# Second attention of a four-layer kernel on eight cores: heads in 32-row strips, queries on partitions

### What is the reference?

```
def _L1_attn_ref(x, wq, wk, wv, wo):      # DIM 256, 32 heads, 8 key heads, HEAD_DIM 8
    q, k, v = heads(x @ wq), heads(x @ wk), heads(x @ wv)
    q, k = _apply_rope(q, cos, sin), _apply_rope(k, cos, sin)
    k, v = repeat(k, 4, axis=1), repeat(v, 4, axis=1)
    scores = einsum('bhqd,bhkd->bhqk', q, k) / HEAD_DIM ** 0.5
    probs = softmax(where(causal, scores, -inf), axis=-1)
    return einsum('bhqk,bhkd->bhqd', probs, v).transpose(0, 2, 1, 3).reshape(b, s, DIM) @ wo

x = x + _layernorm(_L0_attn_ref(_layernorm(x), ...))   # 16 heads of 128
x = x + _layernorm(_L0_ffn_ref(_layernorm(x), ...))    # 704 wide, ternary weights
x = x + _layernorm(_L1_attn_ref(_layernorm(x), ...))
x = x + _layernorm(_L1_ffn_ref(_layernorm(x), ...))    # 1024 wide, silu
```

### What does the change do?

- Preparation: after the rotation tables are multiplied in (one VectorE product of 128 rows instead of two of 64 and a sum), TensorE multiplies by a matrix of 0, 1 and -1 that sums the two halves and lays each key head's 8 rows three times into a strip of 32 partitions of its own, with both signs. ScalarE takes the fp16 high part, VectorE one scaled difference; the results are `q4` and `k4`. The matrix and small helpers are made once, in the new class `Spread`, at the start of the kernel. The masked copies of the queries (`chosen`) are gone.
- Products of S and X read 32 rows (a group's strip) instead of 97; the mask product reads 32 rows too. X is split into two jobs by halves, and the jobs S of other groups stand between them.
- The context has the probabilities as weights (128 queries) and 9 columns of values and ones moving, one accumulation per query tile; the result has the queries on partitions. The strips, the transposes, the copies through `o_sb` and the sums of `outputs` are gone; `finish` divides.
- The output projection turns eight tiles of 64 columns and has 12 products of 64 rows for each of its two token tiles instead of 6 of 128 rows.

```diff
+        spread = Spread(c)
...
+                    following.spread_rows(pe, 0)
                     turn_pairs(pe, 1, f_scaled, f_lo, f_turned)
                     pe.wait_ge(f_lo, GRP * CHUNKS)
                     following.project(pe, 2)
                     following.project(pe, 3)
+                    following.spread_rows(pe, 1)
                     pe.wait_ge(e_added, NT)
                     following.values(pe, 0)
                     following.values(pe, 1)
+                    following.spread_rows(pe, 2)
+                    following.spread_rows(pe, 3)
...
+                    following.rotate(dve, 1)
                     low_pairs(dve, 1, in_chunk, f_hi, f_lo)
-                    following.rotate(dve, 1)
-                    following.low_keys(dve, 0)
+                    following.stack(dve, 0)
                     following.rotate(dve, 2)
-                    following.low_queries(dve, 0)
-                    following.stack_queries(dve, 0, 0)
+                    following.stack(dve, 1)
                     following.rotate(dve, 3)
-                    following.rope_sum(dve, 3)
-                    following.low_keys(dve, 1)
-                    following.low_queries(dve, 1)
-                    following.stack_queries(dve, 1, 0)
-                    following.stack_queries(dve, 1, 1)
-                    following.first_chosen(dve)
+                    following.stack(dve, 2)
+                    following.stack(dve, 3)
+                    following.prepared(dve)
...
+class Spread:
...
+    def vector(self, dve):
+
+        ident = self.c.ident
+        by_row = ident[:, :].rearrange("p (s a d) -> p s a d", s=STRIPS, d=HD1)
+        half = P // 2
+        dve.memset(self.to[:, :, :, :], 0.0).then_inc(self.made, 1)
+        dve.tensor_tensor(self.both[:, :, :, :].rearrange("p i s d -> p (i s d)"), ident[:, 0:half], ident[:, half:P], ALU.add).then_inc(self.made, 1)
+        dve.tensor_reduce(self.turn[:, :], ident[:, :].rearrange("p (s r) -> p r s", s=STRIPS), AX.X, ALU.add).then_inc(self.made, 1)
+        for n in range(2):
+            dve.tensor_reduce(self.low[:, n:n + 1], by_row[:, :, 1 + n, :], AX.XY, ALU.add).then_inc(self.made, 1)
+        dve.tensor_reduce(self.one[:, :], ident[:, 3 * HD1:P:OWN], AX.X, ALU.add).then_inc(self.made, 1)
+        dve.wait_ge(self.made, 6)
+        for n in range(2):
+            rows = self.to[:, n, :, :].rearrange("p i (s a d) -> p i s a d", s=STRIPS, d=HD1)
+            for a in range(3):
+                sign = 1.0 if a == 1 + n else -1.0
+                dve.tensor_scalar(rows[:, :, :, a, :], self.both[:, :, :, :], sign, None, ALU.mult).then_inc(self.made, 1)
+        dve.tensor_copy(self.edge[:, :].rearrange("p (j r) -> p j r", r=OWN),
+                        self.turn[:, :].unsqueeze(1).broadcast_to([P, P // OWN, OWN])).then_inc(self.made, 1)
...
-        terms = [(k, w, a) for w, a in ((0, 0), (1, 0), (0, 1)) for k in range(KT)]
-        pe.wait_ge(self.at_hi, 1)
-        for j in range(NO):
-            for n, (k, w, a) in enumerate(terms):
-                if j == 0 and n == 2 * KT:
-                    pe.wait_ge(self.at_lo, 1)
-                last = pe.matmul(self.y[:, j, :], (c.xT_hi, c.xT_lo)[a][:, k, j * P:(j + 1) * P],
-                                 self.wo_part[w][:, k, :], start=(n == 0), stop=(n == len(terms) - 1))
+        terms = [(j, w, a) for w, a in ((0, 0), (1, 0), (0, 1)) for j in range(self.J)]
+        for h in range(NO):
+            pe.wait_ge(self.at_hi, h + 1)
+            for n, (j, w, a) in enumerate(terms):
+                if n == 2 * self.J:
+                    pe.wait_ge(self.at_lo, h + 1)
+                last = pe.matmul(self.y[:, h, :], self.part[a][:, j, h * P:(h + 1) * P],
+                                 self.wo_part[w][:, j, :], start=(n == 0), stop=(n == len(terms) - 1))
...
-        self.q3 = sb("q3", [self.MAX_ROW, G1 // STRIPS, S], F16)
-        self.qd = sb("qd", [self.MAX_ROW + 1, G1, S], F16)
-        self.k2 = sb("k2", [self.MAX_ROW + 1, G1 // STRIPS, S], F16)
-        self.vg = sb("vg", [P, TB, G1, self.R])
+        self.q4 = sb("q4", [P, G1 // STRIPS, S], F16)
+        self.k4 = sb("k4", [P, G1 // STRIPS, S], F16)
+        self.vg = sb("vg", [P, TB, G1, self.ONE + 1])
+        self.att = sb("att", [P, TB, self.ROWS])
...
+    def spread_rows(self, pe, m):
+
+        n = int(self.JOBS[m][0] == "q")
+        pe.wait_ge(self.turned, m + 1)
+        for i in range(G1 // STRIPS):
+            wait(pe, self.stacked, 2 * (m - 1) + i + 1)
+            pe.matmul(self.spread_bank(i), self.spread.to[:, n, i, :], self.product[:, m, :], start=True, stop=True).then_inc(self.spread_made, 1)
...
+            act.wait_ge(self.spread_made, 2 * m + i + 1)
+            wait(act, self.stacked, 2 * (m - 1) + i + 1)
+            if self.JOBS[m][0] == "k":
+                act.activation(self.high_rows[:, i, :], self.spread_bank(i), ACT.Identity, bias=self.spread.one[:, 0:1]).then_inc(self.high_done, 1)
+            else:
+                act.activation(self.high_rows[:, i, :], self.spread_bank(i), ACT.Copy).then_inc(self.high_done, 1)
...
+    def stack(self, dve, m):
+
+        name, h = self.JOBS[m]
+        n = int(name == "q")
         for i in range(G1 // STRIPS):
+            dve.wait_ge(self.high_done, 2 * m + i + 1)
+            dve.scalar_tensor_tensor(out=in_place((self.k4, self.q4)[n][:, i, :], h), in0=in_order(self.spread_bank(i)),
+                                     scalar=self.spread.low[:, n:n + 1], in1=in_order(self.high_rows[:, i, :]),
+                                     op0=ALU.mult, op1=ALU.subtract).then_inc(self.stacked, 1)
...
-        SC = [[(0, 0, P), (2, 0, 3 * P)], [(3, 0, BANK)], [(1, 0, 2 * P), (5, BANK, 6 * P)], [(4, 0, BANK)], [(5, 0, BANK)],
-              [(4, BANK, 5 * P), (6, BANK, 7 * P)], [(6, 0, BANK)], [(7, 0, BANK)], [(7, BANK, S)]]
-        NS, HALF = len(SC), TB // 2
-
-
-        PLACES = {"X": range(TB), "S": [-10, -10, -9.75, -9.25, -7.75, -7, -6.25, -6, -4.25], "M": [-3], "C": [6.25, 9.75], "O": [12, 17.25]}
+        o_inv = sb("o_inv", [P, 2, TB])
+
+
+        SC = [(0, 0, 0, P), (0, 2, 0, 3 * P), (1, 3, 0, BANK), (2, 1, 0, 2 * P), (2, 5, BANK, 6 * P), (3, 4, 0, BANK), (4, 5, 0, BANK),
+              (5, 4, BANK, 5 * P), (5, 6, BANK, 7 * P), (6, 6, 0, BANK), (7, 7, 0, BANK), (8, 7, BANK, S)]
+        NS, HALF = 1 + SC[-1][0], TB // 2
+        LAST_OF_SLOT = {piece[0]: n for n, piece in enumerate(SC)}
+        XP = [(kt, half) for kt in range(TB) for half in ((1, 0) if kt < HALF else (1,))]
+
+
+        PLACES = {"X": [kt + 0.3 * (kt < HALF and half == 0) for kt, half in XP],
+                  "S": [-14.4 + 0.95 * slot + 0.4 * (LAST_OF_SLOT[slot] == n and SC[n - 1][0] == slot) for n, (slot, _, _, _) in enumerate(SC)],
+                  "M": [-3.8], "C": [t + 2.6 for t in range(TB)], "F": [10.5]}
         PLAN = sorted(((kind, g, i) for g in range(G1) for kind in PLACES for i in range(len(PLACES[kind]))),
-                      key=lambda job: TB * job[1] + PLACES[job[0]][job[2]])
-        WORK = [job for job in PLAN if job[0] in "SMO"]
...
+        def strip(g):
+            return slice(g % STRIPS * R, (g % STRIPS + 1) * R)
+
+        def outputs(g):
+            return c.psum[:, 6 + g % 2, 0:TB * (ONE + 1)].rearrange("p (t m) -> p t m", t=TB)
...
-                    if i == 0 and g in (2, 3):
-                        pe.wait_ge(early_chosen, g - 1)
-                    if i == 0:
-                        wait(pe, q_chosen, g - STRIPS + 1)
-                    for t, a, e in SC[i]:
-                        edge = e == (t + 1) * P
-                        last = pe.matmul(to[:, col:col + e - a], qd[:, g, t * P:(t + 1) * P], k2[:, g // STRIPS, a:e], start=True, stop=not edge)
-                        col += e - a
-                        if edge:
-                            last = pe.matmul(to[:, col - P:col], c.ident_b[:, :], c.mask_scan, start=False, stop=True)
-                    last.then_inc(s_made, 1)
+                    slot, t, a, e = SC[i]
+                    again = i > 0 and SC[i - 1][0] == slot
+                    to, col = work(("S", g, slot)), SC[i - 1][3] - SC[i - 1][2] if again else 0
+                    if not again:
+                        work_free(("S", g, slot))
+                    masked = e == (t + 1) * P
+                    last = pe.matmul(to[:, col:col + e - a], q4[strip(g), g // STRIPS, t * P:(t + 1) * P], k4[strip(g), g // STRIPS, a:e],
+                                     start=True, stop=not masked)
+                    if masked:
+                        last = pe.matmul(to[:, col + e - a - P:col + e - a], edge[strip(g), :], c.mask_scan[strip(g), :], start=False, stop=True)
+                    if LAST_OF_SLOT[slot] == i:
+                        last.then_inc(s_made, 1)
...
-                def scores(g, kt):
-
+                def scores(g, i):
+
+                    kt, half = XP[i]
                     n = TB * g + kt
```

(134 more changed lines are left out.)

209 lines of the change are left out of this document (72 added, 137 removed).

### Where does the old version spend its time?

One profiled execution on the slowest core, in us unless ns is written; L12 is line 12 of the kernel. 1 busy time (PEld: TensorE's weight loads), 2 busy tenths in 40 slices (PEclk: granted clock), 3 DMA queues, 4 the chain that ended last, 5 costly groups with the idle time before them and its releaser, 6 DMA issues. The chain is left out here.

```text
span 611.7 us, 14209 instructions; the slowest of 8 cores (607.4 to 611.7 us)
## 1 busy us (share of the span) xinstructions
PE 556.0 (91%) x5303; PEld 390.2 (64%) x5303; DVE 495.8 (81%) x984; ACT 401.4 (66%) x761; POOL 377.3 (62%) x295
## 2 busy tenths in 40 slices
PE   5988999999999999999999999858987489999796
PEld 4645777776777776776776777644675244443495
DVE  4877898899998889999999998977688777675255
ACT  4377888887878788788788778428445236565332
POOL 0779789788778778878878754039425442990010
PEclk9999999999999999999999999968997769999899
DMA  7559999899899899799798787814000032000000
GB/s 203 162 112 200 204 197 218 162 177 175 156 173 186 142 166 195 139 166 198 138 172 172 134 154 135 147 36 99 1 1 10 9 115 93 1 2 1 1 1 18
DMA packets 168821, 72.94 MB, mean 119 GB/s; under 512 B 155617, under 2 KB 161330, under 8 KB 168754
## 3 DMA queue, kind: packets, MB, share of 16 engines
q1 hardware_dynamic: 168754, 72.04, 61.1%
HBM read 18.00 MB, written 0.26 MB: 30 GB/s over the span
## 5 line engine op out<-in xcount | busy, mean ns | idle before, releaser
L931 ACT ACTIVATE psum<-psum,a_nmax 128x256 f32<-128x256 f32 (+7 forms) x128 | 91.3, 714 | 12.2 <-DVE a_nmax L1099 11.6
L610 POOL TENSOR_TENSOR a_swp<-a_swp,a_sin 128x512 f32<-128x512 f32 x60 | 76.2, 1270 | 37.1 <-DMA a_swp<-a_lin 37.1
L1099 DVE TENSOR_REDUCE a_nmax<-psum 128x1 f32<-128x256 f32 (+7 forms) x128 | 93.0, 748 | 4.1 <-PE psum L768 4.0
L615 POOL TENSOR_TENSOR a_rope<-a_swp,a_cosd 128x512 f32<-128x512 f32 x60 | 76.0, 1267 | 4.7
L2127 ACT ACTIVATE a_prob<-psum 128x1024 f32<-128x1024 f32 (+3 forms) x64 | 39.3, 652 | 39.6 <-PE psum L2086 22.0
L767 PE MATMUL psum<-a_k_hi,a_q_hi 128*128 128x256 f16 (+1 forms) x192 | 62.5, 326 | 2.6 <-POOL a_q_lo L622 1.6
L1039 DVE SCALAR_TENSOR_TENSOR a_cosd<-psum,a_head_bias,a_cos 128x512 f32<-128x512 f32 x62 | 46.2, 746 | 23.0 <-ACT a_lin L875 16.3
L2163 DVE TENSOR_REDUCE a_mx<-psum 128x1 f32<-128x512 f32 (+3 forms) x96 | 47.8, 552 | 19.3 <-PE psum L2065 14.9
L767 PE MATMUL psum<-a_k_lo,a_q_hi 128*128 128x256 f16 (+1 forms) x192 | 62.5, 326 | 0.0
L767 PE MATMUL psum<-a_k_hi,a_q_lo 128*128 128x256 f16 (+1 forms) x192 | 61.7, 326 | 0.0
L875 ACT ACTIVATE a_lin<-psum,a_head_bias 128x512 f32<-128x512 f32 x60 | 41.1, 687 | 22.2 <-PE psum L698 22.1
(11 more groups left out here) (284 smaller groups left out, 1734.8 us busy)
## 6 DMA issues: line engine op xcount, KB each, us to landing
a_swp<-a_lin SPq DMA_DIRECT2D x60, 256.0 KB, 3.8
a_w_raw<-in_L_attn_Wqkv_dram SPq DMA_DIRECT2D x16, 384.0 KB, 5.6
a_wo_raw<-in_L_attn_Wo_dram SPq DMA_DIRECT2D x1, 2048.0 KB
f_raw<-in_L_ffn_w_dram SPq DMA_DIRECT2D x4, 352.0 KB, 5.0
x<-in_x_dram SPq DMA_DIRECT2D x2, 512.0 KB, 7.1
a_rope_tab<-in_rope_dram SPq DMA_DIRECT2D x2, 512.0 KB, 8.1
f_raw<-in_L_ffn_w_gate_dram SPq DMA_DIRECT2D x2, 512.0 KB, 4.9
f_raw<-in_L_ffn_w_up_dram SPq DMA_DIRECT2D x2, 512.0 KB, 4.3
```

Of the source, the lines that this page charges most:

```text
L610: pool.tensor_tensor(swapped_rows, swapped_rows, sin[:, i % 2 * BANK:(i % 2 + 1) * BANK], ALU.mult).then_inc(sin_done[i], 1)
L615: pool.tensor_tensor(turned_rows, swapped_rows, times_cos, ALU.add).then_inc(rope_ready[i], 1)
L931: last = act.activation(slot(g)[:, at:at + n], slot(g)[:, at:at + n], ACT.Exp, bias=nmax[:, b, p:p + 1], accum_out=rowsum[:, b, p:p + 1])
L1099: last = dve.tensor_reduce(nmax[:, u % 2, p:p + 1], slot(g)[:, at:at + n], AX.X, ALU.max, negate=True)
```

### How long did it take before?

| | before |
|---|---|
| median of 3 runs | 612.72 us (612.17 to 613.54) |
| profiled execution | 613.51 us, span 611.7 us |
| TensorE busy | 556.0 us (91%) |
| VectorE busy | 495.8 us (81%) |
| ScalarE busy | 401.4 us (66%) |
| GpSimd busy | 377.3 us (62%) |
| spans of the eight cores | 607.4 to 611.7 us |

### Faster or slower?

Run time went up by 19.3%.

| | before | after |
|---|---|---|
| median, same chip | 613.13 us (612.17 to 614.2, 4 runs) | 730.7 us (729.04 to 736.18, 4 runs) |
| ratio after to before | | 1.193, interval 1.187 to 1.200 |
| spans of the eight cores | 607.4 to 611.7 us | 719.5 to 728.9 us |
| mean granted clock of the cores | 0.960 to 0.974 | 0.837 to 0.849 |

The change costs 117.6 us. In some executions the cores of one half of a chip (0 to 3 or 4 to 7) run several per cent longer than the others at a lower granted clock, whatever the kernel; where that happened in an experiment, its time is read on the cores or in the execution without it.

What follows compares the result with a forecast made beforehand. TensorE was taken to set the pace: plus 1.7 us of work a group less 1.2 of waits, net plus 0.5, over eight groups plus 4; preparation minus 1.5, projection and drain cancelling. Forecast 615 us, range 602 to 629.

Steps and rivals of the forecast that it cites:

- the price of TensorE's work: Second attention, each group: minus 1.6 (overlap), minus 2.9 and 1.0, plus 7.2, giving plus 1.7 us of TensorE work.
- A falling clock: Way further up: TensorE's clock falls in the sparse context, towards 630 us; no chance of its own given.
- The context's price: Second attention: 72 fp32 instructions a group at about 0.10 us each make 7.2 us, replacing 2.9 us a group.
- The overlap of strips: Scores, 4.8 us a group: two groups' products side by side win two thirds of a half, leaving 3.0 to 3.3 us.
- The waits: Second attention: the 1.7 us a group lost in waits should shrink by about 1.2, as context follows each exponential.
- Preparation: Preparation of the second attention: loses many small copies but gains eight fp32 products, minus 1.5 us.
- projection: Output projection after the attention: twice the products, set against a shorter drain, plus and minus 0.5 us.

### Why was the prediction wrong: TensorE's clock, more than its work, set the time?

The forecast was 615 us (602 to 629), the kernel took 730.7 us against 613.13 before. The step that failed is the price of TensorE's work: the sum took every product at full clock, where 512 columns take 0.22 us and a context instruction 0.10 us. A falling clock stood beside the sum as a risk, priced at 630 us. The size of the change was wrong by a factor of more than fifty (2.3 us forecast, 117.6 measured). That the kernel got slower was forecast with a chance of 0.52 against 0.39 for faster, little better than a toss.

The change replaced dense TensorE products by thin ones: scores that read 32 rows instead of 97, and a context of 576 fp32 instructions that load 128 columns of weights and stream 9. Under these the granted clock stood at the half level, 1.2 GHz, from 490 to about 700 us, while TensorE was busy 158.4 of the 160 us between 520 and 680.

**Main cause, shown.** With the changed kernel's products and weight loads kept in number, but scores reading 128 rows and context products streaming 63 columns, the clock was 1.0, a group (one key head with its four query heads) took 13.44 us instead of 24.02, and the kernel 641.9 us, 29.6 over the kernel before on the same chip. Some 88 of the 118 us went with the half clock; the kernel with denser products has no overlap of strips, so this is the clock's share as near as the runs give it. Neither repair is enough by itself: with the wide context products alone the clock stayed at 0.5 and a group took 24.76 us, with 128 rows alone it was 0.5 again and 24.29 us (720.0 us in all). Thin scores are enough to hold it down with little of the context: with 7 of 9 context products left out and scores from 32 rows it was 0.5 (12.07 us a group), and the same with 128 rows had 1.0 (7.60 us). In the kernel before, 32 rows in the scores alone, at the same columns, cost 35.6 us by a clock swinging between its two levels. Entering the attention at full clock doesn't help: dense filler brought it to 1.0, and 8 us after the filler ended it was back at 0.5.

Two things stay open. With the row count the values in the products changed, and the alternation of 32-row products with 128-row ones came and went; no run has 32-row products without that alternation, so which of the two pulls the clock down isn't shown. And dense products spread among the context jobs of the changed kernel, its computation untouched, were not measured.

The Trainium skill, "TensorE: Matmul & The Clock Gate", section "What's actually happening", says that the gate is set by how busy the array has been of late, with a half level for an idle one and the full 2.4 GHz for a busy one. The two levels agree with this trace (0.5 and 1.0). If busy is read as the profile's busy share, the rest doesn't: the profile counts TensorE busy 99 per cent of the time from 520 to 680 us, at 0.5. The measurement decides: here the granted clock fell as products read fewer rows and streamed fewer columns, and the busy share doesn't show that.

**The clock as a risk, under-sized.** The prediction named a falling clock in the sparse context as the way up, and priced it at 630 us. From its own terms the price was legible: all TensorE work of a group, some 10.3 us by its terms, doubles, so eight groups cost about 80 us more. Its range ended at 629 us. It also looked for the cause in the context alone; 32-row scores had no share in it.

**The context's price, near at full clock.** 0.10 us an instruction had been read from a three-column product in another stage. At full clock it measured 0.108 us with 9 columns and 0.112 us with 63; at half clock 0.20 to 0.22. The 72 of a group took 7.9 us at full clock (7.2 forecast), and 16.2 us in the kernel as it ran. The Trainium skill, same page, section "Weight-path perf modes — Fast Weight Load (FWL) and DoubleRow", says that the fast weight load isn't used for fp32 weights. The trace fits this: at full clock, 9 or 63 columns made no difference beyond 0.004 us an instruction, so the load seems to set the pace, and fp16 products of 128 columns, each with its own load of 128 columns, start 0.06 us apart in the changed kernel's preparation.

**The overlap of strips, mis-sized.** 1.6 us a group were to be won as products of two strips (groups whose scores read different sets of 32 rows) run beside each other, a third of the scores' time. At half clock, where a third is 3.2 us, the scores and the rest of a group took 7.85 us instead of the 9.5 with all 128 rows: 1.7 us won, about half of the forecast share. But the context instructions between them took 16.2 us instead of 14.8, 0.13 to 0.25 us more for each of the eight batches that stand between 32-row products. Together they left 0.27 us (24.02 against 24.29). The short stretch at full clock in the run with filler shows the same surcharge: batches of 2, 4 and 6 context instructions took 0.32, 0.55 and 0.76 us, against 0.20, 0.42 and 0.59 between 128-row products.

**The waits, right.** The old order lost 1.7 us a group beside its streaming; at full clock the new one takes 13.44 us for 4.8 of scores and 7.9 of context, so about 0.7 is left, near the 0.5 forecast.

**Preparation, right; projection, missed.** From the last down products to the first scores it became 1.2 us shorter (1.5 forecast), on the traces of two different cores. The output projection was taken as even and costs 5.7 us to the end. It has 24 products of 64 rows for 12 of 128 and eight transpositions for four. All 24 start 0.21 us apart, at the half level; of the old 12 the first six did, and the last six about 0.12 us apart, as the clock had come back by 580.5 us. Up to the statistics of the second token tile that is 8.4 us against 4.3. The other 1.5 us are the 48 filler products behind it, of which the first ran at half clock: they took 7.7 us instead of 5.5 and held up the next transposition, whose input was ready at 702.9 us, until 704.5.

No run has the changed kernel itself at full clock. With denser products in its place a group took 13.44 us against 10.26 before, and the kernel 641.9 us. Even with the whole 1.6 us of overlap on top, a group would take 11.8 us by this, so the change would have been slower at full clock as well: an estimate from these two figures is some 630 to 645 us.

### What carries over to other kernels?

Before TensorE work is cut into thinner products, cost it at both clock levels, since a stage that is busy all the time but reads few rows or streams few columns can stand at half clock from end to end. Read the granted clock beside the busy share, and test a suspect by making a product denser at the same instruction count: if the kernel gets faster with more work in it, it was the clock. Where two products are suspected, make both denser together as well: here each alone left the clock at 0.5. A swap of operands that turns a few wide fp32 products into many narrow ones pays a weight load of 128 columns each time, 0.11 us at full clock here.

### What did the runs show of the hardware that I had not expected?

- TensorE busy 158.4 of 160 us at a granted clock of 0.50; the mean clock of all eight cores fell alike (0.837 to 0.849).
- Rows count, or the alternation with 128-row products that comes with fewer of them: with most of the context left out, the same columns from 128 rows instead of 32 took a group from 12.07 to 7.60 us, by a clock of 1.0 instead of 0.5.
- A batch of fp32 context products costs 0.13 to 0.25 us more between 32-row products than between 128-row ones at half clock, 1.4 us a group; that took back most of the 1.7 us that the overlap of strips won.
- Filler that keeps TensorE busy can end up on the path: with its first part at half clock, 48 products took 7.7 us instead of 5.5 and delayed the work behind them by 1.5 us.
- More work can be free or better: seven times the streamed columns added 0.7 us to a group at half clock (24.76 against 24.02), and with 128 rows besides they took 10.6 us off it.
- Full clock was lost within 8 us of the end of the dense filler, and in those 8 us TensorE was busy for 7.0.
